# Declaring the split activation tensors behind the token buffers instead of beside the weights

### Which function is being tuned?

```python
xn = layernorm(x)
z  = sigmoid(xn @ W_z + b_z)                 # W_z = W_zf | W_zs, 512 x 512
h  = scan(1 - z, z * (xn @ W_h + b_h))       # h[t] = (1-z[t]) h[t-1] + (z * h~)[t]
gate = sigmoid(h @ W_g + b_g)                # 512 x 512
ffn = square(relu(xn @ Ws1)) @ Ws2           # 512 x 256 x 512
routed = sum_e trunc(prob_e) * expert_e(xn)  # prob: softmax of the two best logits
out = x + gate * h + ffn + routed
```

### What was edited?

Six tensors are declared later, so that they lie elsewhere in each partition. xT_hi and xT_lo come behind the small tensors of the normalization, h_hi and h_lo behind h, hidT_hi and hidT_lo behind hid. Nothing else differs: sizes, types, instructions, waits and their order are the same. No other place of use is touched.

```diff
         w1_hi, w1_lo = sb("w1_hi", [P, K, F], F32R), sb("w1_lo", [P, K, F], F32R)
         w2_hi, w2_lo = sb("w2_hi", [P, KF, D], F32R), sb("w2_lo", [P, KF, D], F32R)
-        xT_hi, xT_lo = sb("xT_hi", [P, K, TOK], F32R), sb("xT_lo", [P, K, TOK], F32R)
-        h_hi, h_lo = sb("h_hi", [P, K, TOK], F32R), sb("h_lo", [P, K, TOK], F32R)
-        hidT_hi, hidT_lo = sb("hidT_hi", [P, KF, TOK], F32R), sb("hidT_lo", [P, KF, TOK], F32R)
         wz_in, w2_in = sb("wz_in", [P, K, D])[:, :, :], sb("w2_in", [P, KF, D])[:, :, :]
         wr_in = sb("wr_in", [P, K, NE])
 
@@ -95,13 +92,16 @@
         var_eps = sb("var_eps", [P, SB])
         minus_half = sb("minus_half", [P, SB])
         mean_rstd_all = sb("mean_rstd_all", [P, NB, 2])
+        xT_hi, xT_lo = sb("xT_hi", [P, K, TOK], F32R), sb("xT_lo", [P, K, TOK], F32R)
         z = sb("z", [P, 2, TOK])
         a = sb("a", [P, 2, TOK])
         zh = sb("zh", [P, 2, TOK])
         h = sb("h", [P, K, TOK])
+        h_hi, h_lo = sb("h_hi", [P, K, TOK], F32R), sb("h_lo", [P, K, TOK], F32R)
         gate = sb("gate", [P, K, TOK])
         relu = sb("relu", [P, KF, TOK])
         hid = sb("hid", [P, KF, TOK])
+        hidT_hi, hidT_lo = sb("hidT_hi", [P, KF, TOK], F32R), sb("hidT_lo", [P, KF, TOK], F32R)
         y = sb("y", [P, G, P])
         yT_half = sb("yT_half", [P, 2, G // 2, Q])
```

### What did one profiled run look like?

One profiled execution on the slowest core, in us unless ns is written; L12 is line 12 of the kernel. 1 busy time (PEld: TensorE's weight loads), 2 busy tenths in 40 slices (PEclk: granted clock), 3 DMA queues, 4 the chain that ended last, 5 costly groups with the idle time before them and its releaser, 6 DMA issues.

```text
span 738.6 us, 9938 instructions
## 1 busy us (share of the span) xinstructions
PE 715.6 (97%) x3190; PEld 594.1 (80%) x3190; DVE 533.7 (72%) x901; ACT 241.0 (33%) x403; POOL 23.1 (3%) x38
## 2 busy tenths in 40 slices
PE   5889999999999999999999999999999999999995
PEld 5767888888888888888888888888888888888884
DVE  4459867686786778768677776867777676867656
ACT  2334332333323233242423423333242323333330
POOL 3100000000000000000000000000000000000000
PEclk8799999999999999999999999999999999999998
DMA  9821542516253151634416253341625335160502
GB/s 199 201 57 58 115 114 49 124 58 138 89 111 116 30 137 60 131 96 93 121 31 142 67 124 103 79 115 39 147 75 117 111 62 111 54 146 25 114 0 59
DMA packets 115135, 70.49 MB, mean 95 GB/s; under 512 B 7344, under 2 KB 106160, under 8 KB 115120
## 3 DMA queue, kind: packets, MB, share of 16 engines
q1 hardware_dynamic: 113872, 69.77, 39.5%
q10 hardware_dynamic: 1088, 0.52, 0.2%
q0 software_dynamic: 160, 0.01, 0.0%
HBM read 37.77 MB, written 16.78 MB: 74 GB/s over the span
## 4 chain that ended last, share of the span: by engine, by line
PE 91%; DVE 2%; issue 0%; ACT 0%
PE pj L760 91%; DVE y L634 0%; DVE yT_half L631 0%; DVE x_tok L464 0%; DVE h L570 0%; DVE zh L557 0%; DVE y L644 0%; DVE gate L600 0%; DVE y L648 0%; ACT gate L416 0%; ACT z L382 0%; DVE wh_lo L503 0%; DVE w_lo L509 0%; ACT a L383 0%; PE tp L816 0%
## 5 line engine op out<-in xcount | busy, mean ns | idle before, releaser
L557 DVE SCALAR_TENSOR_TENSOR zh<-pj,bias,z 128x512 f32<-128x512 f32 x64 | 48.1, 751 | 117.4 <-PE pj L760 103.0
L382 ACT ACTIVATE z<-pj,bias 128x512 f32<-128x512 f32 x64 | 44.0, 688 | 247.3 <-PE pj L760 247.3
L760 PE MATMUL pj<-xT_hi,wh_hi 128*128 128x512 f32 (+1 forms) x260 | 102.1, 393 | 6.0 <-DVE wh_lo L503 6.0
L760 PE MATMUL pj<-xT_hi,wh_lo 128*128 128x512 f32 (+1 forms) x260 | 101.8, 391 | 0.0
L760 PE MATMUL pj<-xT_lo,wh_hi 128*128 128x512 f32 (+1 forms) x260 | 101.5, 390 | 0.0
L760 PE MATMUL pj<-xT_hi,wz_hi 128*128 128x512 f32 (+1 forms) x260 | 101.0, 388 | 0.0
L760 PE MATMUL pj<-xT_hi,wz_lo 128*128 128x512 f32 (+1 forms) x260 | 100.8, 388 | 0.0
L760 PE MATMUL pj<-xT_lo,wz_hi 128*128 128x512 f32 (+1 forms) x260 | 100.8, 388 | 0.0
L760 PE MATMUL pj<-h_hi,wg_hi 128*128 128x512 f32 x256 | 99.7, 389 | 0.0
L760 PE MATMUL pj<-h_lo,wg_hi 128*128 128x512 f32 x256 | 99.6, 389 | 0.0
L760 PE MATMUL pj<-h_hi,wg_lo 128*128 128x512 f32 x256 | 99.6, 389 | 0.0
(11 more groups left out here) (92 smaller groups left out, 1127.9 us busy)
## 6 DMA issues: line engine op xcount, KB each, us to landing
x_q<-in_L_attn_x_dram SPq DMA_DIRECT2D x64, 256.0 KB, 4.9
x_tok<-in_L_attn_x_dram SPq DMA_DIRECT2D x15, 1024.0 KB, 5.2
xn_q<-x_tok SPq DMA_DIRECT2D x240, 64.0 KB, 2.1
out_dram<-y SPq DMA_DIRECT2D x60, 256.0 KB, 4.6
x_tok<-in_L_attn_x_dram SPq DMA_DIRECT2D x4, 256.0 KB, 3.9
gate<-in_L_attn_W_g_dram SPq DMA_DIRECT2D x4, 256.0 KB, 7.9
wz_in<-in_L_attn_W_zf_dram SPq DMA_DIRECT2D x4, 128.0 KB, 4.2
wz_in<-in_L_attn_W_zs_dram SPq DMA_DIRECT2D x4, 128.0 KB, 4.6
```

The costliest lines, as they stand in the source:

```text
L382: act.activation(z[:, c % 2, :], u[:, :], ACT.Sigmoid, bias=bias[:, c:c + 1]).then_inc(z_a_ready, 1)
L557: dve.scalar_tensor_tensor(zh[:, c % 2, :], pj_bank(Z_H + 2 * c + 1)[:, :], bias[:, K + c:K + c + 1], z[:, c % 2, :], ALU.add, ALU.mult).t ...
L760: mm = pe.matmul(dst, st, mv, start=(i == 0 and j == 0), stop=end)
```

### How long did it take before?

| | before |
|---|---|
| time, median of 3 runs (lowest to highest) | 740.36 us (738.29 to 741.72) |
| profiled execution, its own time | 740.36 us |
| its span, mean granted TensorE clock | 738.6 us, 0.985 |
| PE busy | 715.6 us (97%) |
| PEld (weight load) busy | 594.1 us (80%) |
| DVE busy | 533.7 us (72%) |
| ACT busy | 241.0 us (33%) |
| POOL busy | 23.1 us (3%) |

### What did the forecast say?

The prediction took TensorE to bound the kernel, busy without a gap from 80 to 720 us. Its sum was 740.4 + 0 us, the read of the moving operand taken as unchanged; it forecast 740.5 us, range 736 to 753 us.

### Did it help?

The edit cost 0.91% of the run time.

The changed kernel takes 746.91 us, median of 6 runs (745.64 to 748.32), against 740.33 us (738.29 to 741.72): ratio 1.0091, 95% interval 1.007 to 1.011. It is slower by 6.6 us, inside the predicted range and on the side that had been given 0.30.

What follows compares the result with a forecast made beforehand.

Steps and rivals of the forecast that it cites:

- the side that had been given 0.30: Whole kernel: the outcome that the changed kernel is slower, chance 0.30, against 0.12 for faster and 0.58 within half a per cent.
- TensorE alone sets the time: Whole kernel: TensorE is 91% of the chain and busy without a gap from 80 to 720 us, 3072 matmuls making 695 us.
- ScalarE and VectorE don't mind: Writes and re-reads of the halves: no price expected at the new places; VectorE has slack, 150.5 us busy in 200.
- I take it as unchanged: sum 740.4 + 0 us: Matmuls of 512 columns: reading the moving operand from its new place was assumed to add 0 us.
- The strongest way to the other side: Matmuls: the moving read pays for its new start; 5 ns more each would give 755.8 us; slower had chance 0.30.
- The other remark: Matmuls: the 12.9 ns excess over 213.3 ns could shrink if it comes from how moving and weight reads fall together.
- the equal step for all operands speaks against both: Matmuls: the same 0.22 to 0.23 us step for all products was taken as evidence against a dearer and a cheaper read.
- The step of 226.2 ns: Matmuls from 80 to 720 us: the predicted time from one to the next, from 884 in each 200 us stretch.

### Why the time came out inside the range but on the other side

**The main cause.** The change put the moving operands of the products at another distance, modulo 256 bytes, from the stationary weights. Before, both started 128 bytes past a multiple of 2048, and each matmul of 512 columns began 226.7 ns after the one before; after the change the moving tensors lie 832 bytes further, 64 past a multiple of 256, and the step is 228.9 ns on average. TensorE is busy without a gap from 80 to 720 us, so the 2.2 ns of each matmul there reach the end: 6.2 us over 2800 matmuls in the traces, 6.8 us for all 3072. The kernel went from 740.33 to 746.91 us, 6.6 us. With the six tensors back beside the weights, but 832 bytes further on, the kernel took 747.81 us (before 739.54 us). With the tensors at those same addresses and the weights shifted by 832 bytes too, it took 739.74 us (before 739.36 us). With the tensors among the token buffers as in the change, but at a distance that is a multiple of 256 again, it took 740.05 us.

**Right: TensorE alone sets the time.** The prediction read 91% of the chain and 884 matmuls in 200 us from the profile, and priced a nanosecond per matmul at 3.07 us of span. That price held: 2.2 ns gave 6.6 us. One execution of the kernel with the six tensors beside the weights and 832 bytes further on had 233.3 ns a step and took 760.99 us, where 739.5 + 3.07 x 6.6 is 759.8 us.

**Right: ScalarE and VectorE don't mind.** The prediction expected no price on their operations, because such operations on tensors that already stood 832 bytes further on were no slower. VectorE's subtractions that write h_lo and xT_lo took 681 and 668 ns after the change, 682 and 667 ns before; ScalarE's writes of h_hi and xT_hi took 629 and 621 ns both times.

**Wrong: "I take it as unchanged: sum 740.4 + 0 us".** This term, the read of the moving operand, was mis-sized: it is 2.2 ns per matmul and not 0. No row showed it at another offset, so 0 was an assumption. The strongest way to the other side was the right one in kind, an extra price per matmul, but it named the moving operand's own new start; that start is free (739.74 us when the weights have moved along). The other remark, that part of the step may come from how moving and weight reads fall together, comes nearest to what acted, and it had been put down as a way to a faster kernel. That 746.91 us lies in the range of 736 to 753 us is luck as far as the mechanism goes: the range was left wide for a price that no row showed. The forecast itself was 740.5 us, and "slower" had 0.30 against 0.58 for no change.

**Wrong: "the equal step for all operands speaks against both".** Every matmul of the kernel before had the same step, and the prediction took this as a sign against a dearer read and against a cheaper one. All weight columns that a product uses begin a multiple of 512 bytes apart, and the moving tensors shared their remainder. So every matmul of the kernel before had a distance that is a multiple of 256 bytes. The rows were equal because they were all the same favourable case, and no evidence of what another distance costs.

**Small: the addresses and the step.** The prediction said that the moving tensors started at whole multiples of 2048 bytes; they started 128 bytes past one, as did the weights. The weights' start was not set beside theirs. The step of 226.2 ns came from dividing 200 us by a count that includes the matmuls cut by the window's edges; from start to start it is 226.7 ns. And of the 3072 matmuls 3024 have 512 columns, the other 48 being run as 96 of 256. None of this changes the sum by more than 2 us, and the forecast did not rest on it.

**What stays open.** Why the distance matters. The Trainium skill, SBUF — State Buffer, section "Who interferes with whom", says that TensorE has two independent read ports, one for the moving operand and one for weight loads, and never waits on another engine. The second half agrees with the runs here, as the place among other engines' buffers cost nothing (740.05 us). The first half can't be the whole of it: at the same addresses of the moving operand the step was 233.3 ns in the one trace with the weights left behind and is 226.7 ns when the weights move along, so the step hangs on the places of both together. That the two reads get in each other's way is the nearest reading, but no run shows where or how. In the timeline the weights loaded during a matmul are those of the next one. All weights of a kernel had the same remainder in every run, so it is also open whether the distance to a matmul's own weights counts or that to the next one's. Nor was it tried what a distance of 192 bytes costs, or whether other types than fp32r behave so.

### What carries over to other kernels?

Where TensorE is busy without a gap, the order in which tensors are declared can cost about a per cent. For fp32r matmuls of this shape, let the moving and the stationary operands start at the same remainder modulo 256 bytes. Unused tensors of 832 and 1216 bytes around the three pairs repaired it here (746.91 to 740.05 us); whether one ahead of the first pair is enough was not tried. And equal durations of all instructions of a kind say nothing on a parameter that is the same in all of them: look first whether the rows vary in what the change varies.

### What did the runs show of the hardware that was not expected?

- The step of a 128x128 by 128x512 fp32r matmul at 2.4 GHz depends on the distance between its moving and stationary operands: 226.7 ns where it is a multiple of 256 bytes (256, 512 and 1024 were each tried, in one execution), 228.9 ns at 64 in three traces and 233.3 ns in a fourth, 231.3 to 232.4 ns at 128 in one execution each of two kernels, and 233.4 ns at 32 in one execution.
- Off the favourable distance the steps run in a pattern: 231.7, 225.8 and 229.2 ns by turns at 64 bytes, and one of the three lies below the favourable 226.7 ns. The pattern may settle in more than one way: the kernel with the six tensors beside the weights and 832 bytes further on had 233.3 ns throughout in one execution of 760.99 us, and the other four took 745.38 to 748.07 us. What chooses between them was not tried. So the levels at 32 and 128 bytes, from single executions, show that these distances cost, but not how 32, 64 and 128 bytes rank.
- At the favourable distance the step is 544 cycles of 2.4 GHz for 512 columns (226.7 x 2.4). The Trainium skill, TensorE: Matmul & The Clock Gate, section "Back-to-back issue gap", lists 518 cycles as the isolated gap of a matmul of that size and about 131 ns as its sustained spacing; in this fp32r stream with a weight load for each matmul the measured 226.7 ns decides.
